# Edge features added, rectified and squared by tile instead of by chunk in a graph network kernel

## The edit

- `add_edge_attr` and `relu_msg` work on one tile (128x128) instead of one chunk (128x896 as a rule), 3 tiles ahead of the sums, 4 from tile 8 and 5 from tile 12; the first tile of a chunk still waits for the gathers of the whole chunk. The gathers wait for the last add of the chunk whose buffer they fill.
- In layers 1 and 2 TensorE squares 14 groups of h ahead of the first sum; the other 84 are spread over the 98 tiles, where there was one for each step.
- In layers 1 and 2 the first six groups of h and the first three chunks of edge features are loaded from the middle of the dense stage before; the wait for all stores of h and z ahead of these loads is gone (each load of h waits for its own store). The later loads of h come after the features in the queue. The weights are loaded among the early groups.

```diff
--- before.py
+++ after.py
@@ -32,6 +32,7 @@
 ZS = 4
 TS = 6
 LEAD = 6
+EARLY = 14
 PAIR_0 = 29
 PUT_0 = 10
 OPEN = 6
@@ -84,6 +85,16 @@
 def tiles_through(n):
 
     return n // NSC * TILES + STARTS[n % NSC] + SIZES[n % NSC]
+
+
+def squared(t):
+
+    return EARLY + max(t, 0) * (GROUPS - EARLY) // TILES
+
+
+def added(t):
+
+    return min(max(t + 3 + (t >= 8) + (t >= 12), 0), TILES)
 
 
 def final_steps():
@@ -388,25 +399,32 @@
                     sp.dma_start(out_groups[g], o_out[k][:, :, :]).then_inc(o_stored[k], 16)
 
             for l in range(LAYERS):
-                if l:
-                    for k in range(2):
-                        sp.wait_ge(row_stored[k], 16 * PAIRS * l)
-                        sp.wait_ge(z_stored[k], 16 * PAIRS * l)
-                for g in range(XS - 1):
-                    load_h(l, g)
-                load_weights(l)
-                for c in range(RING):
-                    load_ea(l, c)
-                for s in range(TILES + LEAD):
-                    if XS - 1 <= s + XS - 1 < GROUPS:
-                        load_h(l, s + XS - 1)
-                    if l == 0 and s < GROUPS:
-                        store_z0(s)
-                    if l == 0 and 2 <= s < GROUPS + 2:
-                        store_y0(s - 2)
-                    t = s - LEAD
-                    if 0 < t < TILES and t == STARTS[CHUNK_OF[t]] and CHUNK_OF[t] + RING - 1 < NSC:
-                        load_ea(l, CHUNK_OF[t] + RING - 1)
+                if l == 0:
+                    for g in range(XS - 1):
+                        load_h(l, g)
+                    load_weights(l)
+                    for c in range(RING):
+                        load_ea(l, c)
+                    for s in range(TILES + LEAD):
+                        if XS - 1 <= s + XS - 1 < GROUPS:
+                            load_h(l, s + XS - 1)
+                        if s < GROUPS:
+                            store_z0(s)
+                        if 2 <= s < GROUPS + 2:
+                            store_y0(s - 2)
+                        t = s - LEAD
+                        if 0 < t < TILES and t == STARTS[CHUNK_OF[t]] and CHUNK_OF[t] + RING - 1 < NSC:
+                            load_ea(l, CHUNK_OF[t] + RING - 1)
+                else:
+                    for g in range(XS, EARLY + XS - 1):
+                        load_h(l, g)
+                        if g == XS + 4:
+                            load_weights(l)
+                    for t in range(TILES):
+                        if t and t == STARTS[CHUNK_OF[t]] and CHUNK_OF[t] + RING - 1 < NSC:
+                            load_ea(l, CHUNK_OF[t] + RING - 1)
+                        for g in range(squared(t) + XS - 1, min(squared(t + 1) + XS - 1, GROUPS)):
+                            load_h(l, g)
                 if l == 0:
                     for k in range(OS):
                         sp.wait_ge(z0_stored[k], 16 * len(range(k, GROUPS, OS)))
@@ -430,6 +448,11 @@
                         if 0 <= i - 3 < GROUPS:
                             store_h(l, i - 3)
                             store_z(l + 1, i - 3)
+                        j = i - GROUPS // 2
+                        if 0 <= j < XS:
+                            load_h(l + 1, j)
+                        elif XS <= j < XS + RING:
+                            load_ea(l + 1, j - XS)
                     else:
                         if 0 <= i - 4 < GROUPS:
                             store_x2(i - 4)
@@ -472,7 +495,7 @@
                 n = l * NSC + c
                 k = n % RING
                 if n >= RING:
-                    pool.wait_ge(msg_add, n - RING + 1)
+                    pool.wait_ge(msg_add, tiles_through(n - RING))
                 rows = H_flat[l]
                 for u in range(SIZES[c]):
                     t = STARTS[c] + u
@@ -673,13 +696,15 @@
                 dve.tensor_tensor(y0_out[k][:, :, :], psY[:, :].rearrange("p (r d) -> p r d", d=D),
                                   linb_bc[:, :, :].to_broadcast([P, R, D]), ALU.add).then_inc(row_up, 1)
 
-            def add_edge_attr(l, c):
+            def add_edge_attr(l, t):
+                c = CHUNK_OF[t]
+                u = t - STARTS[c]
                 n = l * NSC + c
                 k = n % RING
-                rows = slice(0, SIZES[c])
-                dve.wait_ge(src_in[k], 16 * slot_tiles(n))
-                dve.wait_ge(ea_in[k], 16 * slot_chunks(n))
-                dve.tensor_tensor(ea[k][:, rows, :], ea[k][:, rows, :], got[k][:, rows, :], ALU.add).then_inc(msg_add, 1)
+                if u == 0:
+                    dve.wait_ge(src_in[k], 16 * slot_tiles(n))
+                    dve.wait_ge(ea_in[k], 16 * slot_chunks(n))
+                dve.tensor_tensor(ea[k][:, u, :], ea[k][:, u, :], got[k][:, u, :], ALU.add).then_inc(msg_add, 1)
 
             def inject(l, t):
 
@@ -687,7 +712,7 @@
                 u = t - STARTS[c]
                 dve.wait_ge(tile_sum, l * TILES + t)
                 if l < LAYERS:
-                    dve.wait_ge(msg_up, l * NSC + c + 1)
+                    dve.wait_ge(msg_up, l * TILES + t + 1)
                     total, rows = psS[(t - 1) % 3], ea[(l * NSC + c) % RING]
                 else:
                     dve.wait_ge(x2_src[c % RING_X2], 16 * x2_tiles(c))
@@ -818,8 +843,8 @@
                         make_mix(l, t - 2)
                     if l == 0 and s < GROUPS:
                         scale_x(s)
-                    if -2 <= t < TILES - 2 and t + 2 == STARTS[CHUNK_OF[t + 2]]:
-                        add_edge_attr(l, CHUNK_OF[t + 2])
+                    for ahead in range(added(t - 1), added(t)):
+                        add_edge_attr(l, ahead)
                     if l == 0 and s < FOURS:
                         compare(s)
                     if l == 0 and s == TILES // 2:
@@ -974,7 +999,7 @@
                 if t:
                     pe.wait_ge(inj_up, l * (TILES - 1) + t)
                 elif l < LAYERS:
-                    pe.wait_ge(msg_up, n + 1)
+                    pe.wait_ge(msg_up, l * TILES + 1)
                 else:
                     pe.wait_ge(x2_src[0], 16 * x2_tiles(0))
                 if l < LAYERS:
@@ -1045,20 +1070,30 @@
                 last.then_inc(l_mm, 1)
 
             for l in range(LAYERS):
-                for s in range(TILES + LEAD + 3):
-                    t = s - LEAD
-                    if 0 <= t < TILES:
-                        sum_tile(l, t)
-                    if l == 0 and s < FOURS:
-                        spread_ids(s)
-                    if l == 0 and s < GROUPS:
-                        transpose_x(s)
-                    if s < GROUPS:
-                        gram_sums(l, s)
-                    if l == 0 and 1 <= s < GROUPS + 1:
-                        linear_x(s - 1)
-                    if 0 <= t - 3 < TILES:
-                        cross_tile(l, t - 3)
+                if l == 0:
+                    for s in range(TILES + LEAD + 3):
+                        t = s - LEAD
+                        if 0 <= t < TILES:
+                            sum_tile(l, t)
+                        if s < FOURS:
+                            spread_ids(s)
+                        if s < GROUPS:
+                            transpose_x(s)
+                            gram_sums(l, s)
+                        if 1 <= s < GROUPS + 1:
+                            linear_x(s - 1)
+                        if 0 <= t - 3 < TILES:
+                            cross_tile(l, t - 3)
+                else:
+                    for g in range(EARLY):
+                        gram_sums(l, g)
+                    for t in range(TILES + 3):
+                        if t < TILES:
+                            sum_tile(l, t)
+                            for g in range(squared(t), squared(t + 1)):
+                                gram_sums(l, g)
+                        if t >= 3:
+                            cross_tile(l, t - 3)
                 batch_norm(l)
                 n = l * GROUPS
                 transpose_z(n)
@@ -1139,11 +1174,11 @@
                     act.copy(to[:, :, TAIL_P:P], of[:, :, TAIL_P:P])
                     act.activation(to[:, :, 0:TAIL_P], of[:, :, 0:TAIL_P], ACT.Copy, accum_out=h_sums[:, g:g + 1]).then_inc(xT_up, 1)
 
-            def relu_msg(l, c):
-                n = l * NSC + c
-                k = n % RING
-                act.wait_ge(msg_add, n + 1)
-                act.activation(ea[k][:, 0:SIZES[c], :], ea[k][:, 0:SIZES[c], :], ACT.Relu).then_inc(msg_up, 1)
+            def relu_msg(l, t):
+                c = CHUNK_OF[t]
+                row = ea[(l * NSC + c) % RING][:, t - STARTS[c], :]
+                act.wait_ge(msg_add, l * TILES + t + 1)
+                act.activation(row, row, ACT.Relu).then_inc(msg_up, 1)
 
             def copy_total(l, t):
 
@@ -1207,8 +1242,8 @@
                         copy_xT(s)
                     if t >= 0:
                         copy_total(l, t)
```

(4 more changed lines are left out.)

## What the kernel has to compute

```python
for l in range(3):
    msg = jax.nn.relu(h[src] + edge_attr)                  # edge stage: features gathered, added, rectified
    agg = jax.ops.segment_sum(msg, dst, num_segments=n)    # edge stage: summed by destination
    z = (1.0 + eps[l]) * h + agg
    u = z @ W1[l] + b1[l]                                  # dense stage
    mu = u.mean(axis=0)
    var = u.var(axis=0)
    u = gamma[l] * (u - mu) * jax.lax.rsqrt(var + BN_EPS) + beta[l]
    u = jax.nn.relu(u)
    h = jax.nn.relu(u @ W2[l] + b2[l])
    h_list.append(h)
rep = jnp.concatenate(h_list, axis=1)
# x = layernorm(x + rep @ lin_w + lin_b), then layernorm(x + conv(x))
```

## The kernel as it stood

| | before |
|---|---|
| median of 3 runs, us | 2547.6 (2546.84 to 2548.98) |
| profiled execution: its own time / its span, us | 2546.07 / 2544.1 |
| mean granted TensorE clock | 0.971 |
| busy: TensorE, weight load | 2320.2 us (91%), 1682.2 us (66%) |
| busy: VectorE, ScalarE, GpSimd | 1188.2 (47%), 1271.8 (50%), 1228.3 us (48%) |
| DMA over the span | 609.35 MB, 240 GB/s |
| chain that ended last | PE 66%, DVE 7%, POOL 7%, issue 7%, DMA 5%, ACT 4% |

### Profiler output for the unedited kernel

How to read it: one execution, slowest core, us unless ns; L and a number is a source line. 1 busy time by engine, 2 the same in 40 slices (tenths; PEclk the granted TensorE clock), 3 DMA queues, 4 the chain that set the end, 5 groups by cost and what they waited for, 6 DMA issues and landing times.

```text
span 2544.1 us, 46165 instructions
## 1 busy us (share of the span) xinstructions
PE 2320.2 (91%) x13171; PEld 1682.2 (66%) x13171; DVE 1188.2 (47%) x4449; ACT 1271.8 (50%) x2880; POOL 1228.3 (48%) x1195
## 2 busy tenths in 40 slices
PE   6989979999997999999998898999999999977774
PEld 6989945555555985555554896666666666667763
DVE  5766633333333552333332553444444444468875
ACT  2333336666662336666664233444444444368884
POOL 6877567333225777615222777720142121177672
PEclk9999979999998999999999998999999999989998
DMA  7989948777777867878777884766666666566584
GB/s 238 312 304 330 320 145 287 269 263 271 263 258 240 264 201 239 285 250 280 270 251 246 265 266 158 237 216 198 209 222 208 211 203 210 187 198 196 177 271 162
DMA packets 363938, 609.35 MB, mean 240 GB/s; under 512 B 54443, under 2 KB 94606, under 8 KB 363690
## 3 DMA queue, kind: packets, MB, share of 16 engines
q1 hardware_dynamic: 326058, 534.29, 62.8%
q0 software_dynamic: 37632, 72.11, 9.7%
HBM read 328.73 MB, written 282.50 MB: 240 GB/s over the span
## 4 chain that ended last, share of the span: by engine, by line
PE 66%; DVE 7%; POOL 7%; issue 7%; DMA 5%; ACT 4%; SPq 2%; POOLq 0%; DVEq 0%; ACTq 0%
PE ps L1024 18%; PE ps L1018 17%; PE ps L1043 8%; PE ps L1010 5%; PE ps L941 5%; DMA z<-z_rows 4%; PE ps L1032 3%; POOL got L479 3%; POOL hd L509 2%; PE ps L986 2%; PE ps L966 2%; PE ps L1108 1%; PE ps L1097 1%; PE ps L991 1%; DVE ystat L854 1%
## 5 line engine op out<-in xcount | busy, mean ns | idle before, releaser
L509 POOL DMA_INDIRECT hd<-z_rows,dst_i x294 | 293.3, 998 | 954.8 <-DMA z_rows<-z_new 863.7
L1018 PE MATMUL ps<-zT,w 128*128 128x512 f32 x1176 | 561.9, 601 | 4.3 <-ACT zT L1162 4.3
L1024 PE MATMUL ps<-vT,w 128*128 128x512 f32 x1176 | 553.3, 593 | 0.0
L1173 ACT ACTIVATE vT<-ps,bn_bias,bn_scale 128x512 f32<-128x512 f32 x588 | 457.0, 777 | 55.6 <-PE ps L1018 16.8
L764 DVE COPY row<-ps 128x512 f32<-128x512 f32 x196 | 135.5, 691 | 606.6 <-PE ps L1032 603.7
L1018 PEld LDWEIGHTS ps<-zT,w 128*128 128x128 f32 x1176 | 225.4, 192 | 287.7 <-issue 280.9
L517 POOL DMA_INDIRECT z_rows<-hd,put_i x294 | 288.7, 982 | 116.5 <-issue 83.2
L941 PE MATMUL ps<-xg 128*128 128x128 f32 (+1 forms) x2352 | 321.0, 282 | 23.3 <-DMA xg<-h_rows 23.3
L941 PEld LDWEIGHTS ps<-xg 128*128 128x128 f32 (+1 forms) x2352 | 296.9, 198 | 24.4 <-DMA xg<-h_rows 24.4
L1024 PEld LDWEIGHTS ps<-vT,w 128*128 128x128 f32 x1176 | 200.7, 191 | 140.5 <-issue 140.5
L1010 PEld LDWEIGHTS ps<-ident,z 128*128 128x128 f32 x1176 | 146.4, 143 | 186.0 <-issue 123.9
(11 more groups left out here) (170 smaller groups left out, 3815.4 us busy)
## 6 DMA issues: line engine op xcount, KB each, us to landing
z<-z_rows SPq DMA_DIRECT2D x392, 256.0 KB
z_rows<-z_new SPq DMA_DIRECT2D x344, 256.0 KB, 4.1
h_cols<-hT SPq DMA_DIRECT2D x196, 256.0 KB
h_rows<-row SPq DMA_DIRECT2D x196, 256.0 KB, 2.8
xg<-h_rows SPq DMA_DIRECT2D x196, 256.0 KB
got<-h_cols SPq DMA_DIRECT2D x98, 256.0 KB, 2.7
ea<-h_cols SPq DMA_DIRECT2D x98, 256.0 KB, 3.1
xg<-y_rows SPq DMA_DIRECT2D x98, 256.0 KB, 4.0
```

What stands on the lines that cost most here:

```text
L509: pool.indirect_dma_start(hd[:, t, :], None, rows, bass.IndirectOffsetOnAxis(dst_i[:, t:t + 1], 0), bounds_check=rows.shape[0] - 1, oob_is ...
L1018: pe.matmul((psU0, psU1)[c][:, :], w1[:, c * D:(c + 1) * D], zT[n % 2][:, :], start=True, stop=True).then_inc(u_up, 1)
L1024: last = pe.matmul(psH[:, :], w2[:, c, :], vT[n % 2][:, c, :], start=c == 0, stop=c == 1)
L1173: act.activation(vT[n % 2][:, c, :], (psU0, psU1)[c][:, :], ACT.Relu, bias=bn_bias[:, c:c + 1], scale=bn_scale[:, c:c + 1]).then_inc(v_up, 1)
```

## Measured

The edit saved 0.68% of the run time.

The changed kernel takes 2529.0 us, median of 4 runs (2525.0 to 2534.9), beside 2547.2 us for the kernel before (2545.8 to 2549.0, 4 runs): 18.2 us less, a ratio of 0.9932 with a 95% interval of 0.9914 to 0.9950. The profiled execution took 2525.0 us, its span 2523.2 us.

The account below looks back on a forecast made before the run. It took GpSimd's gathers to set the pace in layers 1 and 2: about 25 us less there plus 5 us in layer 0, about 30 us in sum. It predicted 2518 us, between 2502 and 2541.

Parts of the forecast that it names:

- That GpSimd's gathers and puts set the edge stages of layers 1 and 2: Layers 1 and 2: GpSimd sets the pace with 98 gathers in 142.8 us; dense stage starts only after some 14 puts.
- 1.34 us a gather, 11.8 us less for each layer: Layers 1 and 2: each gather falls from 1.46 to 1.34 us, 98 x 0.12 = 11.8 us less per layer.
- 25 us for both layers: Layers 1 and 2: 11.8 us less per layer from gathers and about 1 us for the puts, about 25 us together.
- The gathers beside those stretch by a few hundredths only: Layers 1 and 2: gathers beside the seven by-tile adds of about 0.27 us each lengthen by only a few hundredths.
- The strongest way to a slower time: Layers 1 and 2: each short add holds a gather up 0.27 us, 24 us more, 2571 us; slower given 0.08.
- Layer 0, 5 of 14 us because DMA was 0.99 busy: Layer 0: chunk stalls are some 6% of 240 us, 14 us; with DMA that full, only 5 us counted as gain.

## Review

### Why the prediction had the direction but not the size

The prediction was 2518 us, between 2502 and 2541, 29 us less; measured were 2529.0, 18.2 us less. **Main cause of the gain:** the adds and rectifications by tile end a stall that came once in a chunk, when TensorE waited behind an add of 1.07 us and its rectification. With these alone, the loads and TensorE's order put back, the kernel took 2524.0 us beside 2544.8 for the kernel before (ratio 0.9908, 0.9887 to 0.9928). It is not the only way to some of it: the new order of loads and squarings with the adds left by chunk took 2531.6 us (0.9952, 0.9932 to 0.9971), and the two gains do not add up. **Main cause of the missing part:** in layers 1 and 2 GpSimd's gathers are held up by VectorE's short operations: each tile's add and, right ahead of it, `hd` (the tile's sums added to its nodes' rows) and `mix` (the operand of the cross products). With only 8 of 128 columns in these three no gather took more than 1.037 us, the gathers' stretches were 7.8 and 6.6 us shorter, and the kernel took 2511.4 us.

- **That GpSimd's gathers and puts set the edge stages of layers 1 and 2** held for the changed kernel: with those three operations cut to 8 columns the first transposes of z came 9.8 (layer 1) and 15.6 us (layer 2, both layers together) sooner, 1.4 us of each from layer 0, where nothing differs.

- **The term that was mis-sized: 1.34 us a gather, 11.8 us less for each layer.** The traces show 138.8 / 98 = 1.42 us and 4.0 us less in layer 1, 4.4 in layer 2, so that 25 us for both layers, puts included, became 9.9. The 1.34 was read between two hold-ups, where gathers run in step with VectorE (the 1.03 us taken for a gather alone holds a hold-up of 0.03 us already), and the hold-up of the chunk's add was taken as a cost that goes with the add. It was a coupling. Seven undisturbed gathers take 9.10 us, the cycle of a chunk took 10.44 us, and the hold-ups (1.04 + 0.14 + 4 x 0.04 us) made up just the difference. With the adds left by chunk and only TensorE's and the loads' order changed, the cycle was 10.03 us, the same add held the gather up for 0.77 us instead of 1.04, and the kernel took 2531.6 us.

- **"The gathers beside those stretch by a few hundredths only"** failed with it. The add by tile follows `hd` and `mix` without a gap, so there is now a run of 0.67 us in every step. Beside gathers of 1.30 us, TensorE's steps for a tile last 1.34 us with a squaring and 0.92 without (about one in seven), so the gathers do not stay in step; in layer 1, 15 of 98 were longer than 1.2 us, and all together 10.5 us longer than undisturbed ones. Cutting only the add to 8 columns left 3.2 us of that (4.3 of 9.7 in layer 2), and the kernel took 2517.2 us. The Trainium skill, page "SBUF — State Buffer", section "Who interferes with whom", says that a VectorE instruction with two SBUF inputs contends with a GpSimd instruction that reads SBUF; its section "Summary: rules for kernel authors" adds that the second one to issue waits fully. The trace agrees on the full wait, with 0.65 us more for a gather beside a run of 0.67 us. On the order the measurement differs: that gather began 0.10 us ahead of the run and waited all the same (at what point of its time a gather reads SBUF no row shows).

- **The strongest way to a slower time**, every short add holding a gather up for its full 0.27 us, 2571 us, did not come: most gathers were not held up. Its mechanism was the right one and is what ate the gain; how often it strikes was off (15 of 98 gathers longer than 1.2 us in layer 1), and how long it lasts too (up to the whole run of three, and once 1.65 us).

- **Layer 0, 5 of 14 us because DMA was 0.99 busy**, was too little: the dense stage began 8.6 us sooner (340.6 instead of 349.2), TensorE was busy 50.00 of 50 us where it had been 47.07, and DMA moved 362 instead of 350 GB/s. A busy share of 0.99 was no ceiling there. Another 2.3 us, which the sum did not have, came in the dense stage behind it, where TensorE returned to its upper clock level (2.4 GHz) one group sooner (granted clock 0.78 over the first 13 us instead of 0.55). With the adds by tile alone that stage lasted 427.5 us as well; with the new order alone it lasted 429.8 us as before, and layer 0's edge stage stayed nearly as it was (347.7). So by the two profiles layer 0 brought 10.9 us where 5 were counted, which hid 6 of the 15 us missing in layers 1 and 2: that the total came as near as it did is in part luck.

- **The early squarings and loads** count little on top of the adds by tile: a ratio of 0.9932 (0.9914 to 0.9950) with both, 0.9908 (0.9887 to 0.9928) without them; the intervals overlap. They change what limits the stage. Without them the steps all last 1.34 us, the gathers keep in step (6.0 us longer in layer 1 instead of 10.5), and the last gather waits 5.25 us for a buffer that TensorE's late sums release; with them TensorE is ahead, the gathers lose their step, and the last waits 1.23 us. The gathers' stretch is nearly the same, 138.2 and 138.8 us.

By place, from the two profiles: layer 0's edge stage 8.6 us, its dense stage 2.3, the gathers of layers 1 and 2 together 8.4, the puts behind them 1.5, what is left cancels to 0.1, in all 20.9 us of span (2544.1 to 2523.2).

Left open: why TensorE's clock rose one group sooner behind layer 0, and whether an order of VectorE's operations that breaks up the run of three would win back the 7 us a layer with all the work done; it was not tried.

### What to carry to other kernels

A wait that recurs once in every period, always at the same place, can be a coupling between two engines, as here: its length was then the difference of their periods (10.44 - 9.10 us) and did not tell what removing the operation brings. Compute both periods from the rows, take out the change, and look for what the faster engine meets next. When a long operation is cut into short ones, look at what stands beside each piece: here three short operations in a row held a gather up for 0.65 of their 0.67 us.

### What the runs showed of the hardware

A GpSimd gather can be held up until a whole run of VectorE's operations on SBUF is over, not only the first operation: 0.65 us for three of 0.27 us that follow each other within 0.67 us, 1.04 us beside an add of 1.07 us. In layer 2 of the kernel before, 24 gathers took more than 1.1 us: each was longer than 1.00 us by the time that VectorE's run (`hd`, `mix` and, once in a chunk, the add) still had to go 0.11 to 0.13 us after the gather began. The 12 that began 0.16 to 0.18 us ahead of a run were not held up. Nor does every run hold one up: in layer 1 of the changed kernel a gather at 862.87 us took 1.00 us beside an add of 0.33 us that had begun 0.01 us before it and had waited for an earlier gather's data. With operations of 0.14 to 0.15 us, none of 196 gathers took more than 1.037 us. An engine can so be tied to another one's cycle with no semaphore between them in that place: gathers at 1.34 us a piece beside carries at 1.34 us, 10.01 us for seven beside a cycle of 10.03.
